# A mixture-of-experts stage computed once on 540 gathered rows for each expert, with indirect transfers, in place of twice on all tokens

**Profile.** The page is one execution under the profiler, slowest core; times in us unless marked ns, Lnnn a source line. Parts: engine busy times, 40 slices in busy tenths (PEclk is TensorE's granted clock), DMA queues, the critical chain, the costliest instruction groups (busy, mean ns, idle before and its releaser), DMA issues. The chain is left out here.

```text
span 1772.3 us, 31308 instructions
## 1 busy us (share of the span) xinstructions
PE 1548.4 (87%) x12987; PEld 770.2 (43%) x12987; DVE 744.7 (42%) x1684; ACT 728.6 (41%) x982; POOL 272.7 (15%) x328
## 2 busy tenths in 40 slices
PE   4888997888995999788899989979977899898998
PEld 1545553555553444335434433634442353353336
DVE  5646643636642333457247220033342652562102
ACT  1343452343452333356656522223324474664222
POOL 4329102419200000006300000000000161000000
PEclk9898998898996999999999999989998999999999
DMA  1000001000006000000000100030000000001000
GB/s 68 2 2 2 3 2 43 2 2 2 2 2 220 28 1 6 0 1 2 1 1 2 72 0 0 1 132 0 1 6 0 1 2 1 1 2 72 1 0 13
DMA packets 7712, 30.97 MB, mean 17 GB/s; under 512 B 1168, under 2 KB 2224, under 8 KB 7008
## 3 DMA queue, kind: packets, MB, share of 16 engines
q1 hardware_dynamic: 7568, 28.90, 4.5%
HBM read 25.75 MB, written 3.15 MB: 16 GB/s over the span
## 5 line engine op out<-in xcount | busy, mean ns | idle before, releaser
L753 ACT ACTIVATE prob<-ps 128x1024 f32<-128x1024 f32 (+1 forms) x320 | 282.9, 936 | 318.6 <-PE ps L724 255.1
L659 DVE TENSOR_REDUCE negrows<-ps 128x2 f32<-128x512 f32 x384 | 244.8, 686 | 84.8 <-PE ps L885 47.4
L767 POOL TENSOR_TENSOR kept<-prob,const 128x256 f32<-128x256 f32 x128 | 89.2, 730 | 511.3 <-ACT prob L753 475.2
L806 PE MATMUL ps<-prob,const 128*32 128x256 f32 (+1 forms) x2560 | 159.2, 361 | 0.0
L416 PE MATMUL ps<-xn,early 128*128 128x512 f32 (+1 forms) x288 | 136.4, 625 | 21.4 <-DMA early<-in_moe 18.0
L806 PE MATMUL ps<-prob,v 128*32 128x256 f32 (+1 forms) x1792 | 113.0, 347 | 1.1 <-ACT prob L753 1.1
L356 ACT ACTIVATE sq<-ps 128x512 f32<-128x512 f32 x56 | 33.4, 597 | 169.2 <-PE ps L327 169.1
L428 ACT ACTIVATE k<-ps,vec 128x1024 f32<-128x1024 f32 x56 | 62.1, 1113 | 96.6 <-PE ps L416 96.6
L595 POOL TENSOR_SCALAR rounded_qk<-ya,early 128x256 bf16<-128x256 f32 x64 | 61.0, 959 | 246.9 <-ACT ya L428 125.4
L806 PEld LDWEIGHTS ps<-prob,const 128*32 128x32 f32 x2560 | 77.0, 110 | 48.6 <-issue 13.6
L416 PEld LDWEIGHTS ps<-xn,early 128*128 128x128 f32 (+1 forms) x288 | 55.9, 198 | 96.5 <-issue 52.7
(11 more groups left out here) (267 smaller groups left out, 2396.2 us busy)
## 6 DMA issues: line engine op xcount, KB each, us to landing
early<-in_moe SPq DMA_DIRECT2D x14, 512.0 KB, 9.4
early<-in_feed SPq DMA_DIRECT2D x2, 3072.0 KB, 10.4
late<-in_late SPq DMA_DIRECT2D x1, 3885.0 KB, 15.1
early<-in_early SPq DMA_DIRECT2D x1, 1248.0 KB, 6.6
xw<-in_xT SPq DMA_DIRECT2D x4, 256.0 KB, 3.5
ctx<-in_ctxT SPq DMA_DIRECT2D x4, 256.0 KB, 3.9
x_kept<-xw SPq DMA_DIRECT2D x2, 512.0 KB, 2.7
xn_kept<-xn SPq DMA_DIRECT2D x4, 256.0 KB, 2.4
```

What stands on the lines that cost most here:

```text
L659: op = dve.tensor_reduce(to, src, AX.X, ALU.max, negate=True)
L753: act.activation(K.prob[:, slot(n, i), :, 0:w], K.ra_pair(part.name, "t", b, h)[:, :, 0:w], ACT.Exp, scale=scale).then_inc(*K.ra.free((par ...
L767: pool.tensor_tensor(K.kept[:, i, a, :, :], src, K.C("upper").unsqueeze(1).broadcast_to((P, 2, P)), ALU.mult).then_inc(*K.m.done("kept", p ...
L806: mm = pe.matmul(bank[32 * j:32 * j + 32, at + q0:at + q1], ones if at else value, moving, start=(first and step == 0), stop=(last and ste ...
```

**Starting point.**

| | before |
|---|---|
| median of 3 runs | 1771.87 us (1762.47 to 1774.8) |
| profiled execution, its own time | 1773.97 us |
| span of its profile | 1772.3 us |
| granted TensorE clock, mean | 0.948 |
| TensorE matmul busy | 1548.4 us, 87% of the span |
| VectorE busy | 744.7 us, 42% |
| ScalarE busy | 728.6 us, 41% |
| GpSimd busy | 272.7 us, 15% |
| DMA | 30.97 MB, mean 17 GB/s |

**Computes.**

```python
def _L0_ffn_ref(x, Wg, W1, b1, W2, b2):
    E, K, CAP_RATIO = 8, 2, 1.05
    xf = x.reshape(T, D)                       # T = 2048, D = 128, hidden 512
    gates = jax.nn.softmax(xf @ Wg.T, axis=-1)
    topw, topi = jax.lax.top_k(gates, K)
    C = int(round(K * T * CAP_RATIO / E))      # 538
    e_ord = topi.T.reshape(-1)
    tok_ord = jnp.tile(jnp.arange(T), K)
    oh = jax.nn.one_hot(e_ord, E, dtype=jnp.int32)
    cnt = jnp.take_along_axis(jnp.cumsum(oh, 0) - oh, e_ord[:, None], 1)[:, 0]
    within = cnt < C
    pos = jnp.where(within, cnt, C)
    buf = jnp.zeros((E, C + 1, D), xf.dtype).at[e_ord, pos].add(xf[tok_ord])[:, :C]
    h = jax.nn.gelu(jnp.einsum('ecd,edh->ech', buf, W1) + b1[:, None, :], approximate=False)
    y = jnp.einsum('ech,ehd->ecd', h, W2) + b2[:, None, :]
    y_ord = y[e_ord, jnp.minimum(pos, C - 1)] * within[:, None].astype(y.dtype)
    ...
    return jnp.einsum('tk,tkd->td', cw, y_tk)  # cw: gate of each choice, 0 past the capacity

x = x + _L0_ffn_ref(_layernorm(x, axis=-1), L0_ffn_Wg, L0_ffn_W1, L0_ffn_b1, L0_ffn_W2, L0_ffn_b2)
```

**Change tried.** The experts move out of the second loop into the router block and run once for all 2048 tokens. In the first loop the normalised tokens are also turned to token rows and kept in SBUF, and 4,320 rows of a buffer in HBM are filled with zeros. The router block makes row numbers besides the weights. GpSimd then sends each token's row of 512 bytes to its place among the 540 rows of its expert by indirect transfers, one for each 128 tokens and choice (32 in all); a token past the capacity goes to a row that nobody reads. Each expert loads its 540 rows, turns them, computes on them alone, and stores 540 result rows. 16 indirect transfers fetch the two result rows of each of 1024 tokens; VectorE mixes them by the two weights, and TensorE turns the mix and adds it in PSUM at the start of the pass. The rows of the second pass are fetched and mixed inside the first pass (the second one fetches a set that is not used). The layer 1 weights (3.9 MB) come in eight pieces between the experts' transfers. A DMA reset joins each clearing of the semaphores.

```diff
+SLOT_TILES = 5
+SLOT_ROWS = -(-CAPACITY // SLOT_TILES)
+SLOTS = SLOT_TILES * SLOT_ROWS
+NO_SLOT = EXPERTS * SLOTS
...
     norm_pe(K, pe, "l2", K.xw, added(K, "wp_cross"))
+    for s in range(HALVES):
+        bank = K.rv.claim("by_token", s)
+        pe.wait_ge(*K.rv.freed("l2", "c", s))
+        for i in range(4):
+            mm = pe.transpose(bank[:, tile(i)], K.xn[:, tile(4 * s + i)], K.C("ident"))
+        mm.then_inc(*K.rv.fill("by_token", s))
     bank = K.rv.claim("logits")
-    pe.wait_ge(*K.rv.freed("l2", "c", 1))
+    pe.wait_ge(*K.rv.room("logits"))
     for t in range(TILES):
         mm = pe.matmul(bank[:, EXPERTS * t:EXPERTS * (t + 1)], K.xn[:, tile(t)], K.wg[:, :], start=True, stop=True)
     mm.then_inc(*K.rv.fill("logits"))
@@ -1159,6 +1183,11 @@
...
     norm_dve(K, dve, "l2", K.xn)
+    for s in range(HALVES):
+        dve.wait_ge(*K.rv.full("by_token", s))
+        dve.tensor_copy(K.by_token[:, bass.ds(i * TILES + 4 * s, 4), :],
+                        K.rv.bank("by_token", s).rearrange("p (t f) -> p t f", f=P)).then_inc(
+            *K.rv.free(("by_token", s)))
...
     for c in range(2):
-        oh, a = g[:, 5 + 4 * c], g[:, 3 + 4 * c]
+        oh, kept, at = g[:, 5 + 4 * c], g[:, 3 + 4 * c], g[:, 10 + c]
         place = K.ro.bank("place", c)[:, 0:P].rearrange("p (n e) -> p n e", e=EXPERTS)
+        some, get, put, spare = (col[:, 8 + 4 * c + n, :] for n in range(4))
+        dve.tensor_copy(spare, K.token_id[:, :]).then_inc(*K.m.done("gate", f"token{c}"))
         dve.wait_ge(*K.ro.full("place", c))
-        step(dve.scalar_tensor_tensor(out=a, in0=place, scalar=float(CAPACITY), in1=oh, op0=ALU.is_lt,
+        step(dve.scalar_tensor_tensor(out=kept, in0=place, scalar=float(CAPACITY), in1=oh, op0=ALU.is_lt,
                                       op1=ALU.mult), f"within{c}")
-        step(dve.tensor_tensor(a, a, wide(3 + c), ALU.mult), f"weight{c}")
-    step(dve.tensor_tensor(K.weight[:, :, :], g[:, 3], g[:, 7], ALU.add), "share")
-
-
+        dve.scalar_tensor_tensor(out=at, in0=prio, scalar=-float(SLOTS), in1=place, op0=ALU.mult,
+                                 op1=ALU.add).then_inc(*K.ro.free(("place", c)))
+        dve.wait_ge(*K.ro.freed("place", c))
+        step(dve.tensor_reduce(some, kept, AX.X, ALU.add), f"some{c}")
+        step(dve.tensor_tensor(at, at, kept, ALU.mult), f"own{c}")
+        dve.tensor_tensor(K.share[:, c, :], some, col[:, 3 + c, :], ALU.mult).then_inc(*K.m.done("gate", f"share{c}"))
+        step(dve.tensor_reduce(get, at, AX.X, ALU.add), f"sum{c}")
+        step(dve.tensor_scalar(get, get, float(NO_SLOT), None, ALU.add), f"get{c}")
+        dve.tensor_copy(K.get_at[:, c, :], get).then_inc(*K.m.done("gate", f"get_at{c}"))
+        step(dve.tensor_scalar(spare, spare, 1.0 + TOKENS * c, None, ALU.add), f"spare{c}")
+        step(dve.scalar_tensor_tensor(out=put, in0=some, scalar=-1.0, in1=spare, op0=ALU.mult, op1=ALU.mult),
+             f"less{c}")
+        step(dve.tensor_tensor(put, put, spare, ALU.add), f"off{c}")
+        step(dve.tensor_tensor(put, put, get, ALU.add), f"put{c}")
+        step(dve.tensor_copy(K.put_at[:, c, :], put), f"put_at{c}")
+
+
+def dispatch_pool(K, pool, slots):
+
+    pool.wait_ge(*K.m.since("gate", "max"))
+    for c in range(2):
+        pool.wait_ge(*K.m.since("gate", f"put_at{c}"))
+        for n in range(TOKENS // P):
+            pool.indirect_dma_start(slots[:, :], bass.IndirectOffsetOnAxis(ap=K.put_at[:, c, n:n + 1], axis=0),
+                                    K.by_token[:, n, :], None).then_inc(*K.m.done("put", c, n, n=16))
+
+
+SPLIT_IN, SPLIT_OUT = ((0, 3), (3, 5)), ((0, 4), (4, 5))
+SLOT_HALF = SLOTS // 2
 
 
 def experts_pe(K, pe):
+
+    def turned(e):
+        for part, (lo, hi) in enumerate(SPLIT_IN):
+            bank = K.rv.claim("slots", e, part)
+            if part == 0:
+                pe.wait_ge(*K.m.since(f"slots{e % 2}_loaded", e))
+            if K.rv.reused("slots", e, part):
+                pe.wait_ge(*K.rv.room("slots", e, part))
+            for t in range(lo, hi):
+                mm = pe.transpose(bank[:, (t - lo) * SLOT_ROWS:(t - lo + 1) * SLOT_ROWS], K.slots[e % 2][:, tile(t)],
+                                  K.C("ident", SLOT_ROWS)[:, 0:SLOT_ROWS])
+            mm.then_inc(*K.rv.fill("slots", e, part))
+
     def up(e):
-        loaded = K.m.since("up0_loaded" if e == 0 else f"expert{e}_loaded", 0)
-        project_pe(K, pe, f"up{e}", [K.expert(e, 0, m) for m in range(4)], K.xn,
-                   lambda s: [K.m.since(f"xn{s}_loaded"), loaded])
-
+        pe.wait_ge(*K.m.since(f"expert{e}_loaded"))
+        pe.wait_ge(*K.rv.freed("slots", e, 1))
+        for m in range(4):
+            for s in range(2):
+                bank = K.ra.claim("up", e, m, s)
+                if K.ra.reused("up", e, m, s):
+                    pe.wait_ge(*K.ra.room("up", e, m, s))
+                pe.matmul(bank[:, 0:SLOT_HALF], K.expert(e, 0, m),
+                          K.slots_turned[e % 2][:, s * SLOT_HALF:(s + 1) * SLOT_HALF], start=True,
+                          stop=True).then_inc(*K.ra.fill("up", e, m, s))
+
+    def down(e):
+        for part, (lo, hi) in enumerate(SPLIT_OUT):
+            bank = K.ro.claim("down", e, part)
+            if part == 0:
+                pe.wait_ge(*K.ra.freed("up", e, 3, 1))
+            if K.ro.reused("down", e, part):
+                pe.wait_ge(*K.ro.room("down", e, part))
+            for t in range(lo, hi):
+                for m in range(4):
+                    mm = pe.matmul(bank[0:SLOT_ROWS, tile(t - lo)],
+                                   K.hidden[e % 2][:, m, t * SLOT_ROWS:(t + 1) * SLOT_ROWS], K.expert(e, 1, m),
+                                   start=(t == lo and m == 0), stop=(t == hi - 1 and m == 3), skip_group_check=True)
+            mm.then_inc(*K.ro.fill("down", e, part))
+
+    turned(0)
     up(0)
-    b2 = K.small[0:3 * EXPERTS, 3 * P:4 * P]
-    for s in range(HALVES):
-        bank = K.rv.claim("share", s)
-        pe.wait_ge(*K.m.since("levelled", 2))
-        for i in range(4):
-            mm = pe.transpose(bank[0:3 * EXPERTS, tile(i)], K.levels[:, 4 * s + i, :], K.C("ident"))
-        mm.then_inc(*K.rv.fill("share", s))
-    for s in range(HALVES):
-        bank = K.ro.claim("moe", s)
-        pe.wait_ge(*K.rv.freed("share", s))
-        pe.matmul(bank, b2, K.share[:, half(s)], start=True, stop=False, skip_group_check=True)
-
-    def down(e):
-        if e == 0:
-            pe.wait_ge(*K.m.since("expert0_loaded", 0))
-        for s in range(HALVES):
-            pe.wait_ge(*K.rv.freed("moe", e, s))
-            for m in range(4):
-                mm = pe.matmul(K.ro.bank("moe", s), K.expert(e, 1, m), hidden(K, e)[:, m, half(s)],
-                               start=False, stop=(e == EXPERTS - 1 and m == 3), skip_group_check=True)
-            if e == EXPERTS - 1:
-                mm.then_inc(*K.ro.fill("moe", s))
-            else:
-                mm.then_inc(*K.m.done("hidden_used", e, s))
-
+    turned(1)
     for e in range(EXPERTS):
-        if e:
-            up(e)
-        for s in range(HALVES):
-            bank = K.rv.claim("moe", e, s)
-            if K.rv.reused("moe", e, s):
-                pe.wait_ge(*K.rv.room("moe", e, s))
-            pe.matmul(bank, K.expertsel[0:3 * EXPERTS, e, :], K.shareb[:, half(s)], start=True, stop=True).then_inc(
-                *K.rv.fill("moe", e, s))
-        if e:
-            down(e - 1)
-    down(EXPERTS - 1)
-
-
-def hidden(K, e):
-    return K.q if e % 2 else K.k
+        if e + 1 < EXPERTS:
+            up(e + 1)
+        if e + 2 < EXPERTS:
+            turned(e + 2)
+        down(e)
 
 
 def experts_act(K, act):
     act.preload_act_table_set("gelu_and_others")
     for e in range(EXPERTS):
-        project_act(K, act, f"up{e}", 4, lambda g: hidden(K, e)[:, g, :], ACT.Gelu,
-                    bias=lambda g: K.V("moe_b1", 4 * e + g),
-                    after=lambda g: [K.m.since("hidden_used", e - 2, 1)] if e >= 2 and g == 0 else [])
-    both_tables(act)
+        for m in range(4):
+            if m == 0 and e >= 2:
+                act.wait_ge(*K.ro.full("down", e - 2, 1))
+            act.wait_ge(*K.ra.full("up", e, m, 1))
+            act.activation(K.hidden[e % 2][:, m, :].rearrange("p (s t) -> p s t", s=2),
+                           K.ra_pair("up", e, m, 0)[:, :, 0:SLOT_HALF], ACT.Gelu,
+                           bias=K.V("moe_b1", 4 * e + m)).then_inc(*K.ra.free(("up", e, m, 0), ("up", e, m, 1)))
 
 
 def experts_dve(K, dve):
 
-    rest = K.weight_now
-    dve.wait_ge(*K.m.since("restored", "weight"))
-    for n in range(2):
-        dve.tensor_copy(K.rounded[:, :, :], rest[:, :, :]).then_inc(*K.m.done("levelling", n, 0))
-        dve.wait_ge(*K.m.since("levelling", n, 0))
-        dve.tensor_copy(K.levels[:, :, n * EXPERTS:(n + 1) * EXPERTS], K.rounded[:, :, :]).then_inc(
-            *K.m.done("levelled", n))
-        out = rest if n == 0 else K.levels[:, :, 2 * EXPERTS:]
```

(240 more changed lines are left out.)

**Predicted.** TensorE was taken to bound the kernel where the change acts, the new expert stage to be latency-bound. 1772 - 125 + 32 + 9 = 1688 us; predicted 1685 us, 8 times in 10 between 1645 and 1735.

**Effect.** New time over old: 0.9515, so faster.

The changed kernel takes 1685.05 us (median of 4 runs, 1681.91 to 1688.04) against 1773.34 us before (4 runs): a ratio of 0.9515, 95% interval 0.9472 to 0.9557. The span of its profile (the time from the first to the last instruction of the one execution that was traced) is 1680.3 us against 1772.3 us, 92.0 us less.

What follows compares the result with a forecast made beforehand.

Steps and rivals of the forecast that it cites:

- the zero fill: First loop: filling the HBM row buffer with zeros was claimed to hide in the normalisation, with no time of its own.
- The second stage: Second pass's expert stage: removed, with about 5 us of turning, adding and clock recovery in its place; 125 us saved.
- The first stage: Router, sends, experts, fetches and mix before layer 1: 175 us against 143 before, so 32 us more.
- Turning and resets: Turning token rows in the first loop costs about 5 us and the DMA resets about 4; 9 us in the sum.
- The sends and fetches: Indirect transfers on GpSimd around the experts: estimated 1.3 us each, 32 sends 42 us, 16 fetches 21 us plus landing 3.
- The pace of the experts: First expert stage: latency-bound by requested rows at 10 us an expert, 80 in all; TensorE needs only 4.7 us each.
- The rest of the first stage: Around the experts' 80 us: 12 to first row numbers, 42 sends, 9 to first turned rows, 24 fetches, 8 mixing and end.
- Turning the rows in the first loop: First loop: turning the normalised tokens to token rows was claimed to cost about 5 us.
- The fetches for the next pass: First later pass: fetching the second pass's result rows was claimed to hide behind that pass's feed-forward.

**Why the prediction was right, and which of its steps were wrong.**

The forecast was 1685 us and the time is 1685.05 us. The two terms that carry it (the second expert stage saved, the first one longer) were right. The reason for the experts' pace, the zero fill and the price of turning the rows were wrong, and the exactness is luck.

The terms added up to 1688 us, and the step from there to 1685 has no term. On the profiled executions that sum came out 8 us too high: it went from 1772 to 1688, the spans go from 1772.3 to 1680.3. The second stage was set at 125 us saved and saved 124.6. The first stage was set at 32 us more and took 34.4 more (from the last logits to layer 1, 177.7 us against 143.3), 3.5 of it a wait behind the zero fill. Turning and resets were set at 9 us, and the first loop's last logits are 0.2 us earlier than before, a delay of 3.3 us by the fill included. The last pass was set at nothing and took 1.6 us less. The four runs lie between 1681.91 and 1688.04 us, so that their median met the forecast to 0.05 us is chance.

**The main cause.** The experts work on 8 x 540 = 4,320 rows, not on 8 experts x 2048 tokens = 16,384. Before, TensorE was busy with them for 122.4 us in one pass (the last 109.8 without a gap) and 123.3 us in the other (window, duration, TensorE's busy time first; the granted clock is third from the end):

```profile
562.00:692.50 130.50, 122.35 (x284) 51.68 (x285) 40.09 (x27) 38.19 (x34) 0.24 (x1) 0.94 0.13 52
1166.00:1296.50 130.50, 123.30 (x285) 51.72 (x286) 40.09 (x27) 38.19 (x34) 0.24 (x1) 0.95 0.11 41
```

Now it is busy for 74.8 us once (16.85 in the first 22 us of the stage and 57.97 in the other 64.5). That is 170.8 us less in the stage, and 166.9 us less over the whole kernel, since turning the rows and adding the mix come to it. The span falls by only 92 us since the sorting and fetching of rows has nothing to hide behind: TensorE is idle for the 42 us of the 32 sends and for 30.5 us of the 16 fetches and the mix.

**The second stage (125 us saved): right.** The forecast took away the whole second expert stage and put about 5 us in its place. From the start of layer 1 in one pass to its start in the next the kernel took 603.8 us and takes 479.2 us, 124.6 us less.

**The sends and fetches (1.3 us each, an estimate): right.** They start every 1.27 and 1.25 us. With the 16 sends of the second choice left out, the first expert's rows were requested 20.2 us earlier and the last result was stored 20.35 us earlier, which is 1.27 us for each and shows that they are on the path. The engine's own record is 0.97 us and the next begins 0.30 us later; the landing overlaps the ones behind it. It comes 2.2 us from the issue of a send (the median of the 32):

```profile
slots<-k,put_at POOLq DMA_INDIRECT x32, 2.2
```

The Trainium skill's page "DMA: Bandwidth & Descriptors", section "Anatomy of one DMA — SWDGE (gpsimd) path", gives about 2.0 us plus the bytes over 436 GB/s for one transfer. Worked out from that page's figures, an estimate for the 64 KB of a send is 2.15 us, and the trace's 2.2 us to landing agrees. What 32 sends cost together goes by the 1.27 us between their starts. The Trainium skill's page "Perfetto Trace Analysis", section "DMA Instruction — SWDGE (GPSIMD)", says that the profiler ends such an instruction when its descriptors are written, not when the data has moved: the 0.97 us record beside the 2.2 us landing agrees.

**The pace of the experts: right in its number (10 us forecast, 10.1 to 10.2 measured), wrong in its reason.** The forecast held that the wait for an expert's rows sets the pace and not TensorE. It took 0.43 us for a 128x512 product and 0.12 us for a 128x128 one, so 4.7 us of TensorE for an expert, and put the rest down to the latency of the rows. But the durations behind these figures are of half products: the run of sixteen records in 7.13 us was eight f32 products, since the program has four hidden parts and two halves of tokens for each expert and product. This could be seen before the run: 64 products of the first projection stand as 128 records in a pass, and 16 products for each expert at 0.43 us would give 55 us in a pass where 122.4 us were busy. TensorE needs 8.7 us for an expert, not 4.7. The run that requested each expert's rows one step earlier settles it: the waits for rows went away, TensorE was busy 56.77 of 57.20 us, and the pace fell only from about 10.1 to 8.73 us, with a span of 1674.3 us against 1680.3. Had latency set the pace, it would have fallen to 5 or 6 us. Two errors met here: a TensorE term too small by 4.0 us for an expert and a latency term too large by about as much.

**The rest of the first stage: right in the sum, with small errors both ways.** From the last logits (549.13 us) to the first send (564.38) 15.3 us passed, where 12 were set; 3.5 of them are the wait behind the zero fill. The sends took 40.6 us (set: 42). From the last send's end (604.96) to the first product of an expert (611.57) it was 6.6 us (set: 9), the experts took 81.0 us to the last store (set: 80; the 16 records of 270 columns took 6.72 us for the first expert, at a granted clock of 0.74 in the first 22 us, and 4.05 to 4.10 us for the others, at 1.00 from the third on), and the fetches, the mix and the block's end 34.3 us to the first centering product at 726.86 (set: 32). Together 177.7 us against 175.

**The zero fill: wrong.** It was said to hide in the normalisation. It is 2.2 MB, issued 8 us before the last copy of the pass, and it holds the end of the block. With the fill issued at the start of the pass instead, the step from the last copy to the router fell from 5.25 to 1.75 us (1.57 us before the change) and the step between the loop's two passes from 5.43 to 2.12 us (1.89 before). The router began 6.2 us earlier. The DMA reset, for which 4 us in all were set, shows at most 0.2 us at each of these two block ends.

**Turning the rows in the first loop: oversized.** 5 us were set, and the end of a pass became shorter instead. From the second half's normalised rows (the start of VectorE's operation) to the copy of the logits it takes 3.45 us in the loop's second pass where it took 4.35, and 3.44 us in the first where it took 4.49. The eight turns fill a gap in which TensorE had been idle, and the logit products behind them run at full clock: 1.95 us for 16 records against 3.45. The granted clock is 1.00 there (2.4 GHz) against 0.50 (1.2 GHz), where TensorE had been idle for 2.45 us just before:

```profile
546.00:549.00 3.00, 3.00 (x15) 3.00 (x15) 0.00 (x0) 0.00 (x0) 0.00 (x0) 0.50 0.28 94
```

```profile
547.00:549.00 2.00, 1.98 (x17) 1.86 (x16) 0.69 (x1) 0.00 (x0) 0.00 (x0) 1.00 0.74 292
```

The first line is the kernel before, the second the changed one. With the fill issued early the last logits of the loop are finished at 546.41 us, 2.9 us before those of the kernel before (549.30); about 2 us of that are the two ends of passes, and the other 1 us is not traced to a cause.

**The fetches for the next pass hide: right.** The 16 fetches run from 1032.50 to 1052.24 us, inside the first later pass, and VectorE mixes from 1076.47 us on without waiting for them, since it had been at work for the feed-forward until then; TensorE's work in that part goes on.

**What stays open.** With the later weights loaded in one transfer the stage itself was 4.6 us shorter, but the pass behind it took 3.6 us longer in the one run that was made, at a granted clock of 0.95 against 1.00 in a stretch of 80 us. Why the clock was granted differently there is not shown. The spans are 1680.3 us with pieces and 1679.9 us with one transfer, too close to tell them apart.

**What to carry to other kernels.**

Count the products of a stage from the program and divide the stage's busy time by that count before a duration from the trace goes into a sum: in this trace an f32 product is two records, and a term built on one record is half of the real one. Dispatching tokens to experts pays if the products saved outweigh the transfers that stand alone: here 166.9 us of TensorE went and 75 us came back as waiting, of which 48 indirect transfers at 1.25 to 1.27 us are 61 us. A fill of 2.2 MB issued 8 us before the last work of a block held the block's end here by 3.5 us; issued at the block's start it did not, so such a fill belongs there.

**What the runs showed of the hardware that was not expected.**

- An indirect send of 128 rows of 512 bytes takes GpSimd 0.97 us and starts every 1.27 us, also while 3.9 MB are loaded beside it (486 GB/s moved in that stretch).
- Eight short turns in a gap were paid back: the 16 logit records behind them took 1.95 us at a granted clock of 1.00, against 3.45 us at 0.50 behind a gap of 2.45 us.
- A pass that no edit touches took 3 to 4 us more in three of the single runs, with the same busy time of TensorE in a stretch of 80 us and a lower granted clock there: 0.92 against 0.96 in the last pass (half of the sends; the fill issued early), 0.95 against 1.00 in the one before it (the later weights in one transfer). One span of this kernel does not carry a difference smaller than that; the same point of the program in both traces does.
